# The second attention as a dense product over stored edge counts, in a stack of graph layers

**Profile.** One profiled execution on the slowest core, in us unless ns is written; L12 is line 12 of the kernel. 1 busy time (PEld: TensorE's weight loads), 2 busy tenths in 40 slices (PEclk: granted clock), 3 DMA queues, 4 the chain that ended last, 5 costly groups with the idle time before them and its releaser, 6 DMA issues.

```text
span 5604.7 us, 87245 instructions
## 1 busy us (share of the span) xinstructions
PE 4357.9 (78%) x22438; PEld 3508.1 (63%) x22438; DVE 2835.3 (51%) x9111; ACT 1971.7 (35%) x4346; POOL 1722.1 (31%) x1965
## 2 busy tenths in 40 slices
PE   3666798995887889898989894777877557777773
PEld 1111487884666669797979794666666446666663
DVE  5889411225777641414141416666666665555555
ACT  3999522321000033343433341343333213334331
POOL 2435500002777600000000001545455224444541
PEclk7555799997878689999999997666666666666665
DMA  4333344122333503131313131222222212222223
GB/s 121 84 84 89 79 130 135 51 82 66 104 104 104 94 23 118 39 116 37 117 39 116 35 109 42 66 65 68 63 67 67 39 51 65 66 64 65 66 63 46
DMA packets 247210, 425.76 MB, mean 76 GB/s; under 512 B 71984, under 2 KB 179345, under 8 KB 246795
## 3 DMA queue, kind: packets, MB, share of 16 engines
q0 software_dynamic: 82464, 186.42, 14.0%
q1 hardware_dynamic: 153672, 229.56, 12.5%
q10 hardware_dynamic: 10784, 6.46, 0.5%
HBM read 345.07 MB, written 77.19 MB: 75 GB/s over the span
## 4 chain that ended last, share of the span: by engine, by line
PE 43%; issue 14%; DVE 12%; DMA 7%; POOL 6%; SPq 3%; DVEq 2%; ACT 2%; ACTq 1%; POOLq 0%
PE psO L1096 13%; POOL ARENA L171 6%; DMA ARENA<-source_rows,SLOT 6%; PE psO L1091 5%; PE psO L672 5%; PE psE L1055 3%; PE psO L228 2%; PE psE L655 1%; SPq L975 1%; PE psO L1100 1%; DMA adjacency_blocks<-ARENA 1%; PE psE L1066 1%; PE psL L1060 1%; PE psX L1060 1%; SPq L976 1%
## 5 line engine op out<-in xcount | busy, mean ns | idle before, releaser
L171 POOL DMA_INDIRECT ARENA<-source_rows,SLOT x1392 | 1384.6, 995 | 1754.1 <-issue 1015.3
L1096 PE MATMUL psO<-ACCR,AFR 128*128 128x256 f32 x3125 | 764.7, 287 | 0.0
L1129 DVE SCALAR_TENSOR_TENSOR H<-psO,st,H 128x256 f32<-128x256 f32 x175 | 84.6, 484 | 1006.8 <-PE psO L1100 788.9
L1096 PEld LDWEIGHTS psO<-ACCR,AFR 128*128 128x128 f32 x3125 | 587.4, 188 | 4.8 <-issue 1.7
L1091 PE MATMUL psO<-ACC,ARENA 128*128 128x257 f32 (+1 forms) x2500 | 546.3, 381 | 17.5 <-ACT ARENA L1005 17.5
L1005 ACT CAST AFR<-ARENA 128x3200 fp32r<-128x3200 uint16 x125 | 358.2, 2869 | 538.0 <-PE psO L1100 538.0
L1091 PEld LDWEIGHTS psO<-ACC,ARENA 128*128 128x128 f32 x2500 | 475.0, 190 | 87.7 <-ACT ARENA L1005 22.3
L228 PE MATMUL psO<-ARENA,OHW 128*128 128x256 f32 x928 | 350.0, 514 | 170.4 <-DVE ATT L202 169.0
L292 POOL COPY OH<-X 128x256 f32 (+1 forms) x25 | 10.3, 414 | 1473.8 <-DVEq L1684 1447.0
L1096 PE MATMUL psO<-RECR,AFR 128*128 128x256 f32 x1750 | 417.6, 281 | 0.0
L588 DVE SCALAR_TENSOR_TENSOR W1S<-W1S,gs,psO 128x65 f32<-128x65 f32 (+1 forms) x1160 | 310.5, 317 | 197.2 <-PE psO L672 112.4
(11 more groups left out here) (379 smaller groups left out, 7625.0 us busy)
## 6 DMA issues: line engine op xcount, KB each, us to landing
ARENA<-adjacency_blocks SPq DMA_DIRECT2D x150, 800.0 KB, 4.3
adjacency_slots<-ARENA SPq DMA_DIRECT2D x405, 100.0 KB, 1.8
ARENA<-source_rows,SLOT POOLq DMA_INDIRECT x1392, 2.8
ARENA<-adjacency_slots SPq DMA_DIRECT2D x200, 100.0 KB, 1.9
adjacency_blocks<-ARENA SPq DMA_DIRECT2D x25, 800.0 KB, 3.6
source_rows<-ACC SPq DMA_DIRECT2D x10, 642.5 KB
ACC<-edge_pairs POOLq DMA_DIRECT2D x257, 2.0 KB, 1.9
REC<-edge_records POOLq DMA_DIRECT2D x232, 8.0 KB, 2.1
```

Source lines behind the costliest of these rows:

```text
L171: pool.indirect_dma_start(G[:, s, c, 0:width], None, table[:, :], bass.IndirectOffsetOnAxis(ap=SLOT[:, s, c:c + 1], axis=0))\
L1096: nc.tensor.matmul(psO[:, n % 2, 0:F], AFR[:, n % 2, s, :], rows, start=(s == 0 and part == 0), stop=False)
```

**Starting point.**

| | us |
|---|---|
| median of 3 runs | 5606.98 |
| lowest and highest | 5603.27, 5607.28 |
| the profiled execution's own time | 5606.93 |
| its span | 5604.7 |
| PE (TensorE matmul) busy | 4357.9 (78%) |
| DVE (VectorE) busy | 2835.3 (51%) |
| ACT (ScalarE) busy | 1971.7 (35%) |
| POOL (GpSimd) busy | 1722.1 (31%) |

**Computes.**

```python
def _gat(x, src, dst, W, a_src, a_dst, b, heads, ch, concat):
    h = (x @ W).reshape(n, heads, ch)
    es = (h * a_src).sum(-1)
    ed = (h * a_dst).sum(-1)
    e = jax.nn.leaky_relu(es[src] + ed[dst], SLOPE)      # SLOPE = 0.2
    m = jax.ops.segment_max(e, dst, num_segments=n)
    w = jnp.exp(e - m[dst])
    den = jax.ops.segment_sum(w, dst, num_segments=n)
    alpha = w / den[dst]
    msg = h[src] * alpha[:, :, None]
    out = jax.ops.segment_sum(msg, dst, num_segments=n)
    ...
h = _gat(x, src, dst, W1, a1_src, a1_dst, b1, HEADS, HID, True)
h = jax.nn.relu(_layernorm(h, ln_g, ln_b))
out = _gat(h, src, dst, W2, a2_src, a2_dst, b2, 1, D_OUT, False)
...
x = _layernorm(x + _L3_gnn_ref(x, edge_index, ...), axis=-1)
```

**Modification.** The group loop of the second attention is replaced by `head_*`. For each destination block the stored counts are loaded as 25 tiles (sources in the partitions, destinations in the columns). VectorE finds the largest source score that a destination has (`largest`: the smaller of the count and a score scaled to lie in 0.5 to 1, then the larger of all), three transposes and a reduction bring it to one number per destination, and a product with ones spreads the shifted destination scores over all partitions. ScalarE forms 0.2 times the sum of the scores, VectorE the larger of that and the sum itself (the leaky rectifier), ScalarE the exponential, VectorE multiplies by the counts, and TensorE sums 25 products of 128x257, of which the last column is the denominator. The self-loops are added to the counts. The statistics of the last normalisation are taken block by block. The gather, the table in DRAM behind it and its waits go. So that counts lie in tile order in DRAM, the first convolution packs its widened counts back into 16 bits on VectorE (`packed`) before the store, and the later ones widen them without reordering. In the diff "..." marks what is left out: views of buffers, and the steps that form the scaled scores once.

```diff
--- before.py
+++ after.py
@@ -152,7 +152,7 @@
             return i if isinstance(l, int) and l == 0 else l * conv_ng + i
-        rings = {"c2": 0, "g1": NG // 8, "g2": 2 * (NG // 8)}
+        rings = {"c2": 0, "g1": NG // 8}
         def arrived(name, ring):
@@ -164,7 +164,7 @@
             with pool.Fori(0, ng // 8) as it:
                 for s in range(8):
                     n = at(ng, l, it * 8 + s)
-                    if name in ("g1", "g2"):
+                    if name == "g1":
                         gate(pool, "pool", sem(name + "_msg_done"), n + 1)
                     gate(pool, "pool", sem("idx_ready"), n + rings[name] * 8 + 1)
                     for c in range(2):
@@ -976,7 +976,7 @@
                         sp.dma_start(AU[:, n % 2, w, :], adj[ds(slot, 1), :, :].rearrange("a p k -> p (a k)"))\
                           .then_inc(sem(f"counts_loaded{n % 2}"), 16)
                     for ended in ([t - 1] if t else []) + ([t] if t == NB - 1 else []):
-                        sp.wait_ge(sem(f"counts_loaded{ended % 2}"), 128 * (ended // 2 + 1))
+                        sp.wait_ge(sem("block_packed"), ended + 1)
                         sp.dma_start(blocks[ended, :, :], AU[:, ended % 2, :, :].rearrange("p w k -> p (w k)"))\
                           .then_inc(sem(f"block_stored{ended % 2}"), 16)
                 else:
@@ -1002,8 +1002,13 @@
                 act.wait_ge(sem(f"counts_loaded{n % 2}"), counts_here(n))
                 since(act, "summed", n - 1)
                 wide = AF if layer is None else AFR
-                nc.scalar.copy(wide[:, n % 2, :, :].rearrange("p s (w k) -> p w s k", w=8),
-                               AU[:, n % 2, :, :].rearrange("p w (s k) -> p w s k", k=AW)).then_inc(sem("counts_wide"), 1)
+                if v == 0:
+                    nc.scalar.copy(wide[:, n % 2, :, :].rearrange("p s (w k) -> p w s k", w=8),
+                                   AU[:, n % 2, :, :].rearrange("p w (s k) -> p w s k", k=AW))\
+                        .then_inc(sem("counts_wide"), 1)
+                else:
+                    nc.scalar.copy(wide[:, n % 2, :, :].rearrange("p s d -> p (s d)"),
+                                   AU[:, n % 2, :, :].rearrange("p w k -> p (w k)")).then_inc(sem("counts_wide"), 1)
...
@@ -1106,8 +1111,16 @@
             column(NB - 1)
         def conv_dve(dve, ch, v, bias, scale, layer=None, during=None):
+            def packed(t):
+                dve.wait_ge(sem("counts_wide"), t + 1)
+                nc.vector.tensor_copy(AU[:, t % 2, :, :].rearrange("p w k -> p (w k)"),
+                                      AF[:, t % 2, :, :].rearrange("p s d -> p (s d)")).then_inc(sem("block_packed"), 1)
             for t in range(NB):
                 n = v * NB + t
+                if v == 0 and t in (8, 16):
+                    packed(t // 8 - 1)
                 dve.wait_ge(sem("r_product"), n + 1)
                 nc.vector.tensor_tensor(H[:, t, :], (psL, psX)[n % 2][:, 0:F], bias, ALU.add).then_inc(sem("r_ready"), 1)
                 if layer is not None:
@@ -1129,6 +1142,8 @@
                 nc.vector.scalar_tensor_tensor(H[:, t, :], psO[:, n % 2, 0:F], st[:, scale, t:t + 1], H[:, t, :],
                                                ALU.mult, ALU.add).then_inc(sem("rows_ready"), 1)
                 dve.wait_ge(sem("rows_ready"), n + 1)
+                if v == 0 and t + 2 < NB:
+                    packed(t + 2)
                 if layer is None:
                     nc.vector.bn_stats(bn_six[:, 6 * t:6 * t + 6], H[:, t, :]).then_inc(sem("measured"), 1)
                 else:
@@ -1238,6 +1253,218 @@
                     dve.sem_inc(sem("heavy_ready"), 1)
             return during
+        NEAR = [spare[:, k * 4 * AK:(k + 1) * 4 * AK].bitcast(U16) for k in range(3)] \
+            + [flat_rec[:, 0:4 * AK].bitcast(U16)]
...
+        WGT = ARENA[:, 0:3 * NB * P].rearrange("p (a s d) -> p a s d", a=3, s=NB)
+        TOP = [OH[:, k, :] for k in range(3)]
+        SPREAD = OH[:, 4:6, :].rearrange("p k f -> p (k f)")
+        FULL = [OHW[:, k, :] for k in range(2)]
+        LOOP_TAIL = OHW[:, 2, :]
...
+        FIVE = NB // 5
+        def head_sp(sp):
+            for b in range(NB):
+                if b >= 4:
+                    sp.wait_ge(sem("weights_ready"), 5 * (b - 3))
+                sp.dma_start(NEAR[b % 4].rearrange("p s d -> p (s d)"), blocks[b, :, :])\
+                  .then_inc(sem(f"near_loaded{b % 4}"), 16)
+        def head_pool(pool):
+            pool.tensor_tensor(X[:, :, :], X[:, :, :], VB[:, GB2, :].unsqueeze(1).broadcast_to([P, NB, F]), ALU.add)\
+                .then_inc(sem("rows_added"), 1)
+            pool.wait_ge(sem("rows_added"), 1)
+            for b in range(NB):
+                pool.wait_ge(sem("rows_evicted"), b + 1)
+                pool.tensor_tensor(X[:, b, :], X[:, b, :], H[:, b, :], ALU.add).then_inc(sem("rows_added"), 1)
+        def head_act(act):
+            def exponents(b):
+                act.wait_ge(sem("shift_rows"), b + 1)
+                since(act, "block_summed", b - 2)
+                nc.scalar.copy(FULL[b % 2], psE[:, b % 2, 0:P])
+                for k in range(5):
+                    for t in range(k * FIVE, (k + 1) * FIVE):
+                        last = nc.scalar.activation(WGT[:, b % 3, t, :], psE[:, b % 2, P:2 * P], ACT.Identity,
+                                                    bias=es_low[:, t:t + 1])
+                    last.then_inc(sem("low_ready"), 1)
+            def powers(b):
+                for k in range(5):
+                    act.wait_ge(sem("larger_ready"), 5 * b + k + 1)
+                    part = WGT[:, b % 3, k * FIVE:(k + 1) * FIVE, :].rearrange("p s d -> p (s d)")
+                    nc.scalar.activation(part, part, ACT.Exp).then_inc(sem("powers_ready"), 1)
+            def evicted(b):
+                act.wait_ge(sem("sums_inverted"), b + 1)
+                nc.scalar.activation(H[:, b, :], psO[:, b % 2, 0:F], ACT.Copy, scale=den[:, b:b + 1])\
+                    .then_inc(sem("rows_evicted"), 1)
+            act.wait_ge(sem("ends_ready"), 3)
+            exponents(0)
+            for b in range(NB):
+                powers(b)
+                if b >= 2:
+                    evicted(b - 2)
+                if b + 1 < NB:
+                    exponents(b + 1)
+            evicted(NB - 2)
+            evicted(NB - 1)
+        def head_pe(pe):
+            def turned(b):
+                pe.wait_ge(sem("top_ready"), b + 1)
+                since(pe, "shift_ready", b - 1)
+                for k in range(3):
+                    last = nc.tensor.transpose(psT[:, b % 2, k * P:(k + 1) * P], TOP[k], ident[:, :])
+                last.then_inc(sem("top_turned"), 1)
+            def shift_rows(b):
+                pe.wait_ge(sem("shift_ready"), b + 1)
+                since(pe, "low_ready", 5 * (b - 1))
+                nc.tensor.matmul(psE[:, b % 2, 0:2 * P], ones[:, :], SPREAD, start=True, stop=True)\
+                    .then_inc(sem("shift_rows"), 1)
+            pe.wait_ge(sem("ends_ready"), 1)
+            nc.tensor.transpose(psL[0:2, 0:P], ends, ident[:, :]).then_inc(sem("ends_turned"), 1)
+            pe.wait_ge(sem("ends_ready"), 2)
+            nc.tensor.matmul(psL[:, P:P + 2], ones[0:2, :], spread_ends, start=True, stop=True)\
+                .then_inc(sem("ends_turned"), 1)
+            turned(0)
+            shift_rows(0)
+            turned(1)
+            shift_rows(1)
+            turned(2)
+            for b in range(NB):
+                since(pe, "rows_evicted", b - 1)
+                for t in range(NB):
+                    if t % FIVE == 0:
+                        pe.wait_ge(sem("weights_ready"), 5 * b + t // FIVE + 1)
+                    if t == 10 and b + 2 < NB:
+                        shift_rows(b + 2)
+                    if t == 20 and b + 3 < NB:
+                        turned(b + 3)
+                    last = nc.tensor.matmul(psO[:, b % 2, 0:F + 1], WGT[:, b % 3, t, :], ACC[:, t, 0:F + 1],
+                                            start=(t == 0), stop=(t == NB - 1))
+                last.then_inc(sem("block_summed"), 1)
+        def head_dve(dve, ch):
+            ch.step(nc.vector.tensor_copy(es.unsqueeze(2), ACC[:, :, F:F + 1]))
+            nc.vector.memset(ACC[:, :, F:F + 1], 1.0)
+            nc.vector.tensor_reduce(ends[:, 0:1], es, AX.X, ALU.max)
+            ch.step(nc.vector.tensor_reduce(low_ends[:, 0:1], es, AX.X, ALU.min))
+            ch.step(nc.vector.tensor_scalar(ends[:, 1:2], low_ends[:, 0:1], -1.0, None, ALU.mult))
+            dve.sem_inc(sem("ends_ready"), 1)
...
+            ch.step(nc.vector.tensor_scalar(es_unit, es, ends[:, 0:1], inverse, ALU.subtract, ALU.mult))
+            ch.step(nc.vector.tensor_scalar(es_unit, es_unit, 1.0, None, ALU.add))
+            ch.step(nc.vector.tensor_tensor(shift, ends[:, 0:1], range2, ALU.subtract))
```

(141 more changed lines are left out.)

**Estimate beforehand.** The prediction took VectorE's 22 us per block to bound the new second attention, about 567 us instead of 1013. With the rest unchanged, 5607 - 446 = 5161 us; likeliest 5155, range 5070 to 5260 us.

**Effect.** New time over old: 0.9133, so faster.

The kernel took 5120.91 us (median; 5118.74 to 5123.83) against 5607.13 us before: a ratio of 0.9133, 95% interval 0.9117 to 0.9149. The profiled execution has a span of 5122.1 us, 482.6 us less than before.

The account below looks back on a forecast made before the run.

Parts of the forecast that it names:

- its sum of 567: New dense second attention: 25 blocks at 22 us, plus 18 for the last two blocks, start and drain; about 567 us.
- The main cause: Second attention: the 1013 us gathered-edge loop, its engines waiting for each other, becomes a VectorE-bound pipeline of about 567 us.
- TensorE's and ScalarE's own sums: Work per destination block in the new part: TensorE's 25 products 11 us, ScalarE's additions, exponentials and eviction about 13 us.
- The period: New part, per destination block: VectorE's operations and waits sum to 22 us and set the pace, 25 x 22 = 550 us.
- The interpolation between operations on 65 and 256 columns: VectorE's scalar-tensor-tensor on 128 columns, estimated from 214 ns on 65 and 400 ns on 256: 275 ns each.
- the waits and the rest: VectorE per block: shift chain, inverse and statistics to about 3 us, waits in the chains 1 or 2 us.
- The start and the drain: Ends of the new part: the start adds 25 us before the blocks, the drain 10 us after them.
- The repacking "should hide": First convolution: a few us of VectorE repacking per block should hide under an 11 us TensorE product.
- Why the old loop was slow: Old second attention, 1013 us: no engine full, because gather, look-up, exponential and sum wait for each other.
- The way to a slower time: New part: engines take turns instead of overlapping, 46 us a block, 1150 us, about 5750 us in all; slower 0.03.

**Why the prediction was right, and which of its terms were not.**

The forecast was 5155 us, 5070 to 5260; the time is 5121 us. That it came so near is in part luck: the new part took 55 us less than its sum of 567, and began 19 us later than the forecast had it, and the two errors partly cancel.

**The main cause: held.** The second attention, with the normalisation's statistics, took 1013 us as a loop over gathered edges and takes 512 us as a dense product, because VectorE now works without gaps at 19.4 us for each of 25 blocks. Two runs show that VectorE sets this: with 22 of its operations per block left out, the kernel took 4982.7 us and the period fell to 13.9 us, with VectorE still busy 97% of the time; with 12 of TensorE's 25 products per block left out, it took 5116.9 us and the period stayed at 19.4. TensorE's and ScalarE's own sums, forecast at 11 and 13 us a block, measured 13.6 and 10.9, both below VectorE's.

**The period: right mechanism, too long by 2.6 us.** The prediction put 13.8 us on fifty operations over 128 columns, 3.9 on the five over 640, 3 on the rest and 1 to 2 on waits, 22 in all. Measured were 13.2, 4.0, 2.3 and none. The interpolation between operations on 65 and 256 columns, 275 ns, was good: 266 ns (133.6 us for 503). The mis-sized terms are the waits and the rest, some 2 of the 2.6 us. The small operations are short, most of them 0.15 to 0.3 us, and the search, in which each operation waits for the third one before it, shows no gap: 22 operations in 5.86 us, the same 266 ns each. Over 25 blocks the 2.6 us are 65 us.

**The start and the drain: 9 us too short.** From the first copy to the first full block it took 31.7 us, not 25, because VectorE's copy of 25 columns stood still for 8 us under a GpSimd addition (8.17 us, and 0.18 with the addition moved behind it, which however only moved the hold and made the start 37 us). The drain, from the end of VectorE's work on the last block's weights to the end of the part, took 12 us, not 10: VectorE waited 10.15 us for the products of the last block. So the sum is 567 - 65 + 7 + 2 = 511, measured 512.

**The repacking "should hide": missed.** The prediction argued from a TensorE product of 11 us per block in the first convolution. At that pace (10.8 us) only the first blocks followed each other. Behind them TensorE did not hold the stretch, though it was busy 182 of 200 us: the period was about 12.6 us before the change as after it, and in the changed kernel, from 760 to 960 us, TensorE waited 17.4 us for the widened counts, while ScalarE, which widens them, waited 156.5 us for loads (engine line waited for: us in total, times, longest us):

```profile
ACT ARENA L1006 <- DMA ARENA<-adjacency_slots: 156.5, 16, 10.6
...
PE psO L1096 <- ACT ARENA L1006: 17.4, 12, 2.3
```

With the repacking the stretch took 363.9 to 365.0 us in four traces, without it 359.6 to 363.3 in four, about 3 us on the mean; that the store's wait for the repacking does this is argued, not shown by itself. In addition, the untouched loop of the first attention took 942 us in every trace with the repacking and 932 to 936 without; the cause of that is open. Of the 18.8 us by which the new part began later, 10.2 lie in that loop, 3.7 in the first convolution, 3.2 in the dense layer ahead of the first attention (38.5 us against 35.3; both values come with and without the repacking) and 1.6 ahead of the first widening. So 482 of the 501 us reached the end.

**Why the old loop was slow: half told.** The prediction said that no engine was full and that gather, look-up, exponential and sum waited for each other. With half of its gathers left out, the old loop was only 28 us shorter (909.5 instead of 937.9), so the gathers alone did not hold it. TensorE stood right behind them: its granted clock fell from 0.65 to 0.56, one instruction of its products of 128x257 took 618 ns on the mean instead of 588, and the chain of waits ran over its products and look-ups. Leaving out half of the products too brought the loop to 820 us, at a clock of 0.50. So easing the gathers alone showed 3%, with a second limit right behind them; what easing the products alone would have shown was not run. The dense form drops both.

**The way to a slower time did not come about.** Turns of 46 us a block were priced at 5750 us. The order of the work, two blocks ahead in the search for the largest score and one ahead in the exponents, left VectorE no wait of any size.

**What to carry to other kernels.**

When a loop of short steps over four engines is replaced by a dense pipeline, add up each engine's work per block from rows of the same shape, and take the largest sum as the period; the chain of waits may name another engine, and a run that thins one engine's work tells which it is. A loop in which no engine is full may still have a second limit right behind the first, so removing one wait need not pay. Look at what holds a stretch before you call added work there hidden: here the product of the busiest engine held it only at first.

**What the hardware showed that I had not expected.**

Some operations of VectorE and GpSimd shut each other out. VectorE's copy of 25 columns took 8.17 us beside a GpSimd addition, from 4584.25 to 4592.42 us, and 0.18 us when the addition was moved behind it; three operations that took 0.67 us then took 13.95. The addition in the changed kernel:

```profile
4578.69 13.69 POOL L1283 TENSOR_TENSOR X<-X,VB 128x6400 f32<-128x6400 f32 x1
```

Not every operation is shut out: VectorE's last copies of the dense layer's products (out of `psO`, 256 columns) ran beside the same addition in 0.42 us each, as ahead of it. It works the other way too. The group of GpSimd's additions over 256 columns in the changed kernel (shortest/median/longest ns):

```profile
L1288 POOL TENSOR_TENSOR X<-X,H x25: 722/5737/5744, 4661.9 to 5095.0; 128x256 f32<-128x256 f32 x25
...
4797.92 5.74 POOL L1288 TENSOR_TENSOR X<-X,H 128x256 f32<-128x256 f32 x1 [13.68 <-ACT H L1310]
```

The shortest, 0.72 us, ran while VectorE was idle; those of 5.74 us, the median, began inside the series of 22 operations of the search and ended just behind it (4797.92 + 5.74 = 4803.66, where the series ran from 4797.21 to 4803.07). With these 22 operations left out the same additions had a median of 0.95 us:

```profile
L1288 POOL TENSOR_TENSOR X<-X,H x25: 722/948/3059, 4633.2 to 4947.8; 128x256 f32<-128x256 f32 x25
```

The Trainium skill, page "SBUF — State Buffer", section "SBUF: two separate sides", calls the pair of ports that the two engines share an exclusive lock, which is held for a whole instruction while the other side blocks. The traces agree, with 8.17 against 0.18 us, and show in addition that GpSimd did not get in between the operations of one dense series.

TensorE's clock moved with its work. In the new part its mean was 0.85. It rose to 0.98 where the blocks followed each other sooner, and fell to 0.70 where half of the products were left out and TensorE waited more. In the old loop it fell from 0.65 to 0.56 when half of the gathers went, with almost the same number of TensorE's instructions in 800 us (2945 and 2977); at the lower clock they kept it busy for 716 us instead of 622. Why it fell there is open.
